# Own scan of a state space layer: the order of TensorE's pieces within a step

## The chip, the cores and the metric

The kernel runs as one program on the 8 cores of one Trainium2 chip (two dies: cores 0 to 3 and 4 to 7). The metric is the device time in microseconds (us) of the slowest core, as a median of several runs. No core waits for another, so the slowest one alone sets the time.

## What is computed

The reference is one layer on x of 4 x 4096 x 1024. It normalises x, and adds a state space branch and a gated feed-forward branch (with 4-bit blockwise quantised operands) to it. The part that matters here is the state space branch, with E = 2048 channels and 16 states:

```python
x = _rmsnorm(resid, norm_w)
skip = x @ skip_w.T
x = silu(_causal_depthwise_conv(x @ in_w.T, conv_w, conv_b))
A = -exp(A_log)
delta = softplus(x @ wd1.T @ wd2.T + wd2_b)
Bm, Cm = x @ wb.T, x @ wc.T
# for each token t, channel e, state n:
h[e, n] = exp(delta[t, e] * A[e, n]) * h[e, n] + delta[t, e] * x[t, e] * Bm[t, n]
y[t, e] = sum_n h[e, n] * Cm[t, n]
y = (y + x * W_D) * silu(skip)
out = resid + y @ out_w.T
```

## The kernel before

Two cores share one of the 4 sequences. The even cores take its first 21 tiles of 128 tokens, the odd cores the other 11. The feed-forward branch, the projections and the convolution come first on every core. The odd cores then need the state that the first 21 tiles leave behind, which they work out for themselves in a stage of their own (prefix_state). The last large stage of both kinds is `scan_own`, which the change touches, and a short `project_out` follows it.

`scan_own` cuts the core's own tokens into chunks of 7 tiles (896 tokens): three chunks on the even cores, and one of 7 and one of 4 tiles (512 tokens) on the odd cores. For each chunk it goes over 16 groups of 128 channels. One group of one chunk is called a **block** here, `w` in the code; an even core has 48 blocks, an odd core 32. A block has 16 **steps**, one per state, `n` in the code (`k = 16 w + n` runs on). In step n:

- ScalarE (ACT) makes `s_ab` = exp(delta * A), line 1801;
- TensorE (PE) makes u(n) = delta * x * B in `s_psu`, line 1618 (`make_u`): 14 small products of 64 columns (8 in the chunk of 512 tokens), from the turned operand `s_dxT`;
- VectorE (DVE) scans `s_hb` = `s_ab` * h + u along the tokens, line 1839;
- GpSimd (POOL) multiplies with C into `s_hcb`, line 1880;
- TensorE adds the product of four steps earlier into `s_psy`, line 1628 (`sum_y`).

`s_psu` has two buffers, so u(n) waits for the end of scan n-2, and scan n waits for u(n). `s_ab`, `s_hb` and `s_hcb` have four.

Each engine has its list written out by hand, and takes it strictly in that order. Between the steps stand the pieces that are made once in a block. On TensorE: `low_delta` for the coming block (steps 1 and 4, line 1579), `open_y` (step 5, line 1637), the product for silu(skip) in four pieces of four matmuls (`skip`, line 1656), two groups of transposes for the coming block (`turned`, steps 12 and 14, line 1605), and, in 14 blocks of each chunk but the first, three pieces of the output projection of an earlier chunk (`output`, steps 11, 13 and 15, line 1669). On ScalarE: `seed` (step 6), the delta of the coming block (`grow`, steps 5 and 8, and `delta`, step 8), `take_skip`, which moves the first half of the skip product out of its PSUM bank `s_pso` (line 1752), `high` (step 11, line 1735), `take_skip` for the second half (step 12), `silu` (step 13, line 1757), which changes ScalarE's function table and has the exponential behind it change it back, and `evict` (step 15 and step 1 of the coming block, line 1744), which moves the transposes out of the bank `s_psz`. On GpSimd: `product` (step 5, line 1855) and `low_term` (step 8, line 1861). On VectorE: `gate` for the block before (step 3, line 1812), and `add_residual` (step 0, line 1817).

The waits that bind these pieces:

- both halves of the skip product use `s_pso`: the second half waits for `take_skip` of the first;
- both groups of transposes use `s_psz`: the second group, ahead of u(14), waits for the first `evict`, which stands behind the exponential of step 14 on ScalarE;
- an exponential of step n waits for the end of scan n-4.

Of the kernel before, what the change touches and what calls it, by code (L numbers as in the profile page):

```python
# [40 lines left out]
def build_nc():  # L41
# [1340 lines left out]
    def scan_own(NO, first, oww, late):  # L1382
# [77 lines left out]
        def width(w):  # L1460
            return chunks[w // ET][1]

        def part(w, h):

            nt = width(w) // 128
            n0 = (nt + 1) // 2
            return (0, n0) if h == 0 else (n0, nt - n0)
# [13 lines left out]
        with nc.Block() as blk:  # L1481
# [89 lines left out]
            def _(pe):  # L1571
# [69 lines left out]
                def skip(pe, w, h, k0):  # L1641

                    if k0 == 0:
                        if h == 1:
                            pe.wait_ge(s_sk.sem, 3 * w + 1)
                        else:
                            pe.wait_ge(s_kw[w % 2].sem, 16 * (w // 2 + 1))
                            if w % ET == 0:
                                pe.wait_ge(s_xr.sem, 16 * (w // ET + 1))
                            if w - 1 in piece_at:  # L1650
                                pe.wait_ge(o_sum.sem, piece_at[w - 1] + 1)
                            elif w > 0:
                                pe.wait_ge(s_sk.sem, 3 * w - 1)
                    t0, nt = part(w, h)
                    for kd in range(k0, k0 + 4):
                        mi = pe.matmul(ps_o[:, 0:nt * 128], skw[w % 2][:, kd, :], xrc[:, t0:t0 + nt, kd, :],  # L1656
                                       start=(kd == 0), stop=(kd == 7))
                    if k0 == 4:
                        mi.then_inc(s_kp.up())
# [17 lines left out]
                for k in range(U * NS + 4):  # L1677
                    w, n = k // NS, k % NS
                    if k < U * NS:
                        if w + 1 < U and n in (1, 4):  # L1680
                            low_delta(pe, w + 1, n // 4)
                        if w + 1 < U and n in (12, 14):
                            turned(pe, w + 1, n // 14)
                        if n == 5 and w > 0:
                            open_y(pe, w)
                        if n in (6, 7, 9, 10):
                            skip(pe, w, n // 9, 4 * (n % 3 == 1))
                        if w in piece_at and n in (11, 13, 15):
                            output(pe, piece_at[w], *{11: (0, 5), 13: (5, 11), 15: (11, ET)}[n])
                        make_u(pe, w, n)  # L1690

                    upto = k - 4
                    if w > 0 and n == 4 and k < U * NS:
                        upto -= 1
                    while summed <= upto:
                        sum_y(pe, summed)
                        summed += 1

            @blk.scalar
            def _(act):  # L1700
# [26 lines left out]
                def delta(act, w):  # L1727
                    d = dtile[w % 2][:, 0:width(w)]
                    act.activation(out=d, in_=d, func=AF.Ln, bias=1.0)._wait_ge(
                        s_ex.sem, ex_before(w + 1) - 1).then_inc(s_ex.up())  # L1730
# [41 lines left out]
                for k in range(U * NS):  # L1772
                    w, n = k // NS, k % NS
                    col = w % ET * NS + n
                    if n == 1 and w > 0:
                        evict(act, w, 1)
                    if n == 5 and w + 1 < U:
                        grow(act, w + 1, 0)
                    if n == (6 if w else 2):
                        seed(act, w)  # L1780
                    if n == 8 and w + 1 < U:
                        grow(act, w + 1, 1)
                        delta(act, w + 1)
                    if n == 9:
                        take_skip(act, w, 0)
                    if n == 11 and w + 1 < U:
                        high(act, w + 1)
                    if n == 12:
                        take_skip(act, w, 1)
                    if n == 13:  # L1790
                        silu(act, w)
                    if n == 15 and w + 1 < U:
                        evict(act, w + 1, 0)
                    if k >= 4:
                        act.wait_ge(s_h.sem, k - 3)
                    if 4 <= k < (NCK - 1) * ET * NS + 4:
                        p = k - 4
                        pc, pw = p % (ET * NS), width(p // NS)
                        act.activation(out=h0_sb[:, pc:pc + 1], in_=hb[p % 4][:, pw - 1:pw],  # L1799
                                       func=AF.Copy).then_inc(s_c.up())  # L1800
                    act.activation(out=ab[k % 4][:, 0:width(w)], in_=dtile[w % 2][:, 0:width(w)], func=AF.Exp,  # L1801
                                   scale=A_sb[:, col:col + 1])._wait_ge(
                                       s_ex.sem, ex_before(w + 1)).then_inc(s_a.up())
# [206 lines left out]
```

## Time and profile before

| what | us |
|---|---|
| median of 3 runs | 2871.32 |
| lowest and highest of them | 2867.16 and 2872.96 |
| span of the profiled execution, slowest core (core 2) | 2901.5 |
| spans of cores 4, 5, 6, 7 in it | 2860.7, 2859.3, 2862.8, 2865.0 |
| spans of cores 0, 1, 3 in it | 2867.6, 2876.4, 2886.8 |
| scans on core 2 (768 of 128 x 896) | 1529.6 busy, 2060 ns each |
| products of line 1880 on core 2 (768) | 1425.2 busy, 1889 ns each |

The profile gives each instruction's start and duration, what an engine waited for before it, and the clock granted to TensorE. The execution's own time stands in the profile only as the span of its slowest core, 2901.5 us, which is 30.2 us above the median of the runs; the cores of the other die are within 12.1 us below the median. `PE` is TensorE's matmuls, `PEld` its weight loads.

### The profile page before, as it was taken

The numbers are of one execution on the slowest core, as the hardware profiler recorded it, in microseconds if no ns is written. First come the engines' busy times: TensorE is split into PE (matmuls) and PEld (weight loads), VectorE is DVE, ScalarE is ACT, GpSimd is POOL, SyncE is SP. The second block draws the span as 40 slices with busy tenths as digits, with TensorE's granted clock in tenths as the row PEclk, the third lists the DMA queues.
The fourth block names the chain that finished last, engine by engine and source line by source line (L and its number), as shares of the span: only waits on it lengthen the run. The fifth ranks groups of instructions, "written<-read, shape, count | busy, mean of one in ns | idle before, by whom it ended". The sixth has DMA issues, their size and how long they took to land. (4 is left out here: it accounts for less than half of the span.)

```text
span 2901.5 us, 56647 instructions; the slowest of 8 cores (2859.3 to 2901.5 us)
## 1 busy us (share of the span) xinstructions
PE 2207.0 (76%) x19743; PEld 1174.2 (40%) x19743; DVE 2506.8 (86%) x1899; ACT 1991.8 (69%) x2867; POOL 2386.9 (82%) x1674
## 2 busy tenths in 40 slices
PE   1278889999899898477776667777777677777777
PEld 1234444455444444244443334444444344444433
DVE  7888886899556688599999999999999999999991
ACT  7866663676323455688888878888888777777760
POOL 6777775677555356799999999999999999999990
PEclk9988887999999999689889988888888888899988
DMA  6634534788544533831111144222111612222204
GB/s 227 207 119 176 178 135 149 230 298 291 176 148 163 211 122 147 205 93 33 28 28 28 28 106 95 75 58 57 56 57 57 158 53 63 78 57 56 57 29 157
DMA packets 204082, 339.88 MB, mean 117 GB/s; under 512 B 56675, under 2 KB 114454, under 8 KB 203798
## 3 DMA queue, kind: packets, MB, share of 16 engines
q1 hardware_dynamic: 203798, 336.17, 37.3%
q8 instruction: 168, 2.75, 0.4%
q14 instruction: 116, 0.95, 0.1%
HBM read 234.06 MB, written 102.07 MB: 116 GB/s over the span
## 5 line engine op out<-in xcount | busy, mean ns | idle before, releaser
L1839 DVE TENSOR_TENSOR_SCAN s_hb<-s_ab,h_sb,s_psu 128x896 f32<-128x896 f32 x768 | 1529.6, 2060 | 64.9 <-PE s_psu L1618 56.7
L1880 POOL TENSOR_TENSOR s_hcb<-s_hb,s_Crep 128x896 bf16<-128x896 f32 x768 | 1425.2, 1889 | 26.4 <-DVE s_hb L1839 17.2
L1801 ACT ACTIVATE s_ab<-s_dt,A_sb 128x896 f32<-128x896 f32 x768 | 784.7, 1031 | 51.4 <-DVE s_hb L1839 50.8
L1618 PE MATMUL s_psu<-s_Bd,s_dxT 128*128 128x64 bf16 x10752 | 486.7, 201 | 334.0 <-DVE s_hb L1839 312.1
L1618 PEld LDWEIGHTS s_psu<-s_Bd,s_dxT 128*128 128x128 bf16 x10752 | 425.7, 103 | 600.6 <-issue 576.1
L1628 PE MATMUL s_psy<-s_hcb,eye_sb 128*128 128x512 bf16 (+1 forms) x1536 | 466.0, 396 | 53.2 <-POOL s_hcb L1880 51.5
L450 POOL TENSOR_TENSOR w_x<-w_x,w_sml 128x1024 f32<-128x1024 f32 (+1 forms) x152 | 281.1, 1849 | 157.8 <-DVE w_sml L524 150.3
L494 DVE SCALAR_TENSOR_TENSOR w_x<-w_big,w_x 128x1024 f32<-128x1024 f32 (+1 forms) x304 | 348.5, 1146 | 22.2 <-ACT w_big L731 16.7
L443 POOL TENSOR_TENSOR w_q<-w_x,w_sml 128x1024 bf16<-128x1024 f32 (+1 forms) x152 | 281.1, 1849 | 49.5 <-DVE w_x L494 46.2
L559 PE MATMUL f_psg<-wall,f_xq 128*128 128x448 bf16 (+1 forms) x1008 | 246.3, 392 | 52.8 <-ACT f_h L686 52.1
L565 PE MATMUL f_psu<-wall,f_xq 128*128 128x448 bf16 (+1 forms) x1008 | 237.4, 382 | 4.6 <-DVE w_x L501 4.6
L731 ACT ACTIVATE w_big<-w_x 128x1024 f32<-128x1024 f32 (+1 forms) x152 | 150.1, 987 | 111.1 <-DVE w_x L494 106.7
L1656 PE MATMUL s_pso<-s_xrc,s_skw 128*128 128x512 bf16 (+1 forms) x768 | 211.3, 404 | 9.3 <-DMA s_xrc<-sxo 9.3
L518 DVE TENSOR_REDUCE w_sml<-w_x 128x64 f32<-128x1024 f32 (+1 forms) x152 | 176.8, 1163 | 8.9 <-DMA w_x<-wg 4.5
L596 PE MATMUL w_pst<-eye_sb,w_q 128*128 128x128 bf16 x1158 | 103.6, 240 | 103.8 <-ACT wall L679 62.5
L679 ACT ACTIVATE f_hqT<-w_pst 128x896 bf16<-128x896 bf16 (+1 forms) x63 | 59.8, 949 | 169.2 <-PE w_pst L596 169.2
L579 PE MATMUL f_psd<-wall,f_hqT 128*128 128x512 bf16 x630 | 163.4, 405 | 7.9 <-DVE f_r L510 7.9
L559 PEld LDWEIGHTS f_psg<-wall,f_xq 128*128 128x128 bf16 x1008 | 98.3, 103 | 169.1 <-issue 118.9
L896 PE MATMUL c_psx<-wall 128*128 128x512 bf16 (+1 forms) x768 | 158.2, 361 | 10.7 <-DMA wall<-sxo 10.7
L510 DVE TENSOR_TENSOR f_r<-f_psd,f_r 128x512 f32<-128x512 f32 x84 | 57.8, 689 | 124.2 <-PE f_psd L579 124.0
L565 PEld LDWEIGHTS f_psu<-wall,f_xq 128*128 128x128 bf16 x1008 | 101.9, 102 | 123.9 <-issue 63.7
L1799 ACT ACTIVATE h_sb<-s_hb 128x1 f32<-128x1 f32 x512 | 98.2, 192 | 73.8 <-DVE s_hb L1839 73.7
(116 smaller groups left out, 2940.9 us busy)
## 6 DMA issues: line engine op xcount, KB each, us to landing
racc<-f_r SPq DMA_DIRECT2D x63, 512.0 KB, 5.7
w_xl<-x_own SPq DMA_DIRECT2D x42, 512.0 KB, 4.8
f_r<-racc SPq DMA_DIRECT2D x42, 512.0 KB, 6.4
sxc<-c_xc SPq DMA_DIRECT2D x48, 448.0 KB, 2.7
s_xct<-sxc SPq DMA_DIRECT2D x48, 448.0 KB, 4.8
f_xq<-sxq SPq DMA_DIRECT2D x63, 256.0 KB, 5.6
s_ymt<-sym SPq DMA_DIRECT2D x28, 512.0 KB, 6.1
s_skw<-sskw SPq DMA_DIRECT2D x48, 256.0 KB, 4.9
```

The lines of the kernel that those rows point to most:

```text
L443: pool.tensor_tensor(wq[c % 3][:, :width(c)].rearrange("p (m k) -> p m k", k=16), x3(c), spread(c, 0), ALU.mult)._wait_ge(w_rd.sem, 2 * (c ...
L450: pool.tensor_tensor(x3(c), x3(c), spread(c, 1), ALU.mult)._wait_ge(w_rc.sem, c + 1).then_inc(w_dv.up())
L494: return v.scalar_tensor_tensor(x, b, BIG + 4.0, x, ALU.max, op)
L518: v.tensor_reduce(scale(r, 0), x3(r), axis=AX.X, op=ALU.max, apply_absolute_value=True).then_inc(w_mx.up())
L559: mi = pe.matmul(ps_g[:, :sl], x[:, kd, :], gu[:, 0, kd, s * sl:(s + 1) * sl], start=(kd == 0), stop=(kd == 7))
L565: mi = pe.matmul(ps_u[k % 2][:, :sl], x[:, kd, :], gu[:, 1, kd, s * sl:(s + 1) * sl], start=(kd == 0), stop=(kd == 7))
L1618: mi = pe.matmul(ps_u[k % 2][:, tb * 64:(tb + 1) * 64], dxT[w % 2][:, tb, :], Bd[:, n, tb % 2, tb // 2, :], start=True, stop=True)
L1628: mi = pe.matmul(ps_y[:, c0:c0 + cw], eye_sb[:], hcb[k % 4][:, c0:c0 + cw], start=False, stop=(n == NS - 1))
L1656: mi = pe.matmul(ps_o[:, 0:nt * 128], skw[w % 2][:, kd, :], xrc[:, t0:t0 + nt, kd, :], start=(kd == 0), stop=(kd == 7))
L1801: act.activation(out=ab[k % 4][:, 0:width(w)], in_=dtile[w % 2][:, 0:width(w)], func=AF.Exp, scale=A_sb[:, col:col + 1])._wait_ge(s_ex.sem ...
L1839: v.tensor_tensor_scan(hb[k % 4][:, 0:width(w)], ab[k % 4][:, 0:width(w)], ps_u[k % 2][:, 0:width(w)], h0_sb[:, col:col + 1], ALU.mult, AL ...
L1880: pool.tensor_tensor(hcb[k % 4][:, 0:wd], hb[k % 4][:, 0:wd], Crep[:, n, 0:wd], ALU.mult)._wait_ge(s_h.sem, k + 1).then_inc(s_hc.up())
```

## The change

On TensorE `make_u` of a step goes ahead of that step's skip and output pieces, and the four skip pieces stand in steps 7, 8, 9 and 10 in place of 6, 7, 9 and 10. The first and second piece make the first half, the other two the second half, as before. The transposes of steps 12 and 14, `open_y` and `low_delta` keep their place ahead of `make_u`. On ScalarE the first `take_skip` goes from step 9 to step 10. No instruction is added or removed.

```diff
@@ tensor, inside step n of block w
                         if n == 5 and w > 0:
                             open_y(pe, w)
-                        if n in (6, 7, 9, 10):
-                            skip(pe, w, n // 9, 4 * (n % 3 == 1))
+                        make_u(pe, w, n)
+                        if n in (7, 8, 9, 10):
+                            skip(pe, w, n // 9, 4 * (n % 2 == 0))
                         if w in piece_at and n in (11, 13, 15):
                             output(pe, piece_at[w], *{11: (0, 5), 13: (5, 11), 15: (11, ET)}[n])
-                        make_u(pe, w, n)
@@ scalar, inside step n of block w
-                    if n == 9:
+                    if n == 10:
                         take_skip(act, w, 0)
```

## Rows read from the trace of the kernel before

**Rows 1.** The view of the cores: span and mean granted clock.

```profile
core 6: 2862.8 us, clock 0.912
core 7: 2865.0 us, clock 0.845
```

**Rows 2.** Scans (line 1839) of core 6: VectorE's idle time ahead of them, times.

```profile
  PE s_psu L1618: 61.3, 59
```

**Rows 3.** Core 6, VectorE busy (count), clock, DMA: 15 blocks of chunks 0, 1, 2.

```profile
1191.47:1696.34 504.87, 490.44 (x257) 0.88 0.17 46
1732.46:2244.42 511.96, 498.40 (x270) 0.85 0.23 65
2279.90:2789.90 510.00, 496.96 (x269) 0.91 0.20 56
```

**Rows 4.** Core 7, the same: 15 blocks of 896 tokens, 14 of 512.

```profile
1945.64:2446.63 500.99, 490.33 (x257) 0.90 0.16 43
2475.71:2797.47 321.76, 288.24 (x253) 0.85 0.24 74
```

**Rows 5.** Core 6, block 24, VectorE: steps 3 to 5, steps 6 to 15, residual.

```profile
1978.30 6.02 DVE L1839 TENSOR_TENSOR_SCAN s_hb<-s_ab,h_sb,s_psu 128x896 f32<-128x896 f32 x3
1985.20 19.82 DVE L1839 TENSOR_TENSOR_SCAN s_hb<-s_ab,h_sb,s_psu 128x896 f32<-128x896 f32 x10 [0.89 <-PE s_psu L1618]
2004.94 0.66 DVE L1817 TENSOR_TENSOR s_rp<-s_pso,s_rp 128x512 f32<-128x512 f32 x1
```

**Rows 6.** The same block, TensorE: start, us, instruction.

```profile
1982.71 1.84 PE L1656 MATMUL s_pso<-s_xrc,s_skw 128*128 128x512 bf16 x4
1984.39 0.57 PE L1618 MATMUL s_psu<-s_Bd,s_dxT 128*128 128x64 bf16 x14
...
1989.40 0.57 PE L1618 MATMUL s_psu<-s_Bd,s_dxT 128*128 128x64 bf16 x14 [0.37 <-DVE s_hb L1839]
...
1990.18 0.81 PE L1656 MATMUL s_pso<-s_xrc,s_skw 128*128 128x384 bf16 x4
...
1999.44 0.49 PE L1605 MATMUL s_psz<-eye_sb,s_hl 128*128 128x128 bf16 x6 [0.55 <-ACT s_dxT L1744]
1999.78 0.57 PE L1618 MATMUL s_psu<-s_Bd,s_dxT 128*128 128x64 bf16 x14
```

**Rows 7.** The same block, ScalarE: second half of skip, first eviction of transposes.

```profile
1991.04 0.49 ACT L1752 ACTIVATE s_skt<-s_pso 128x384 f32<-128x384 f32 x1 [0.29 <-PE s_pso L1656]
...
1998.19 1.00 ACT L1744 ACTIVATE s_dxT<-s_psz 128x1024 bf16<-128x1024 bf16 x1
```

**Rows 8.** Core 6, block 6, GpSimd, from step 5 on.

```profile
1372.29 2.08 POOL L1855 TENSOR_TENSOR s_dxt<-s_dt,s_xct 128x896 f32<-128x896 f32 x1 [0.23 <-ACT s_dt L1729]
...
1379.88 1.89 POOL L1861 TENSOR_TENSOR s_hl<-s_dxt,s_hl 128x896 bf16<-128x896 f32 x1
1381.73 11.12 POOL L1880 TENSOR_TENSOR s_hcb<-s_hb,s_Crep 128x896 bf16<-128x896 f32 x6
```

**Rows 9.** Core 2, block 40 (last chunk), ScalarE: as rows 7.

```profile
2576.94 0.49 ACT L1752 ACTIVATE s_skt<-s_pso 128x384 f32<-128x384 f32 x1 [0.50 <-PE s_pso L1656]
...
2583.81 1.00 ACT L1744 ACTIVATE s_dxT<-s_psz 128x1024 bf16<-128x1024 bf16 x1
```

**Rows 10.** Core 6, block 0, TensorE: the first skip piece.

```profile
1168.40 1.87 PE L1656 MATMUL s_pso<-s_xrc,s_skw 128*128 128x512 bf16 x4 [11.33 <-DMA s_xrc<-sxo]
```

**Rows 11.** Core 7, block 24 of 512 tokens: VectorE's scans of steps 6 and 14.

```profile
2644.81 1.28 DVE L1839 TENSOR_TENSOR_SCAN s_hb<-s_ab,h_sb,s_psu 128x512 f32<-128x512 f32 x1 [0.71 <-PE s_psu L1618]
...
2656.13 1.28 DVE L1839 TENSOR_TENSOR_SCAN s_hb<-s_ab,h_sb,s_psu 128x512 f32<-128x512 f32 x1 [0.80 <-PE s_psu L1618]
```

**Rows 12.** The same block, ScalarE: second half of skip.

```profile
2649.02 0.38 ACT L1752 ACTIVATE s_skt<-s_pso 128x256 f32<-128x256 f32 x1 [0.34 <-PE s_pso L1656]
```

**Rows 13.** Core 6, block 24: busy of PE, PEld, DVE, ACT, POOL, clock, DMA.

```profile
1974.10:1984.30 10.20, 8.17 (x59) 3.81 (x57) 10.20 (x6) 7.61 (x13) 10.12 (x6) 0.50 0.48 125
1984.30:2004.80 20.50, 16.91 (x217) 9.81 (x218) 19.61 (x11) 18.95 (x31) 20.01 (x12) 1.00 0.10 37
```

## Prediction, made before the changed kernel was run

> **What bounds the kernel now.** I read the view of the cores first, because two kinds of core run here and only the slowest counts. Core 6 (even) and core 7 (odd) end within 2.2 us of each other [rows 1]: neither kind has room, and a gain must come on both. The slowest core of this execution, core 2, is 30 us above the median of the runs; its scan stage starts some 40 us late and is no longer than core 6's, so I work from cores 6 and 7, which are within 9 us of the median, and set their change upon the median, 2871.3 us.
>
> Next, what VectorE waits for ahead of its scans: 61.3 us for u from TensorE, 59 times, on core 6 [rows 2]. That is all the change could win there. Some of it lies in the first block of a chunk, where loads are late; the rest is a habit. Block 24, a typical one of chunk 1, shows it [rows 5, 6]: skip piece 6 stands ahead of u(6), runs at 1.84 us for four matmuls of 512 columns because the clock is at its lower level until 1984.3 [rows 13], and so u(6) starts at 1984.39, ends at 1984.96, and scan 6 starts at 1985.20 (0.24 behind it) instead of 1984.24. Ten scans take 19.82 us, so one costs (19.82 - 2.05)/9 = 1.974 us. The block loses 0.96 us (0.89 of idle time and 0.07 of overlap).
>
> A block takes 504.87/15 = 33.66 us in chunk 0 of core 6, 511.96/15 = 34.13 in chunk 1 and 510.00/15 = 34.00 in chunk 2 [rows 3]; on core 7 it takes 500.99/15 = 33.40 us, and 321.76/14 = 22.98 with 512 tokens [rows 4].
>
> The other bound is GpSimd. Six products take 11.12 us, so (11.12 - 1.89)/5 = 1.846 each, sixteen 29.54; `product` and `low_term` add about 2.04 and 1.85 [rows 8]. Sum 33.43 us: no block of 896 tokens can be shorter for long. In chunk 0 the blocks are near that, in chunks 1 and 2 there are 0.7 and 0.6 us to win.
>
> **The change, step by step, in block 24.** Step 6 on TensorE is left with u(6), which can start at the end of scan 4. The wait of 0.96 us is gone: scan 6 at 1984.24, and the others every 1.974 behind it. In the warm part (clock 1.00 from 1984.3 on [rows 13]) a step of u, a skip piece and `sum_y` is about 0.41 + 0.87 + 0.37 = 1.65 us, less than 1.974, so steps 7 to 10 put no new wait on u. A piece behind u(n) also fills time in which TensorE would wait for scan n-1. All this speaks for the change.
>
> What it costs is the time at which the skip product is ready. Before, piece 10 stood ahead of u(10): it started 0.78 us behind u(9) [rows 6], ended at 1990.99, and ScalarE took it at 1991.04 [rows 7], before scan 8 had ended (1985.20 + 2 x 1.974 + 2.05 = 1991.20). Now it stands behind u(10), which waits for scan 8. Scan 8 would end at 1984.24 + 2 x 1.974 + 2.05 = 1990.24; u(10) starts 0.18 later (as u(9) does behind scan 7, 1985.20 + 1.974 + 2.05 = 1989.22 to 1989.40), the piece 0.40 behind u, and lasts 0.81: 1991.63, and ScalarE takes it at 1991.68. That is 0.64 later than before, although all scans up to here are 0.96 earlier.
>
> Behind that `take_skip` stands a chain without a gap. On ScalarE: the exponential of step 12, the change of table and silu, the change back, exponentials 13 and 14, and the first `evict`: from 1991.04 to 1998.19 + 1.00 = 1999.19, 8.15 us [rows 7]. TensorE's second group of transposes waits for it (1999.44) and stands ahead of u(14) (1999.78 to 2000.35) [rows 6]; with 0.24 scan 14 may start at 2000.59. It did start at 1985.20 + 8 x 1.974 = 2000.99: 0.40 us of slack. Now the chain ends 0.64 later, 2001.23. Scan 14 wants to start at 1984.24 + 15.79 = 2000.03. So **a wait of 1.20 us appears ahead of scan 14**, in place of the 0.96 ahead of scan 6, and the block is 0.24 us longer. Queued behind this wait on TensorE are u(14), `sum_y` and the last output piece; VectorE waits for the first, GpSimd for VectorE. The exponential of step 13 (ready 0.1 us ahead of scan 13 by the same count) is close to a wait but not in one. SP's queue and the transfers are not touched, and no DMA moves.
>
> The first `take_skip` (step 10 now) waits for piece 8, ready at 1986.19 + 0.20 + 0.40 + 0.87 + 0.05, some 1.7 us behind scan 6; the exponentials 10 and 11 behind it end before 1991.5 and are not what binds.
>
> **The sum.** A block without any of the two waits is 34.14 - 0.96 = 33.18 us with the residual (0.66 less 0.08 of overlap [rows 5]), 32.60 without. With 1.20 it becomes 34.38 and 33.80.
>
> - Chunk 0, even core: 33.80 against 33.66, 15 blocks: +2.1 us. Odd core: against 33.40: +6.0.
> - Chunk 1, even: 34.38 against 34.13, 15 blocks: +3.7.
> - Chunk 2: no carries are copied on ScalarE, and the chain from `take_skip` to the end of `evict` is 2583.81 + 1.00 - 2576.94 = 7.87 us [rows 9], 0.28 shorter. The wait is 0.92, the block 34.10 against 34.00: +1.5.
> - Chunk 1, odd core (512 tokens): scan 6 waits 0.71 [rows 11], which goes. But piece 7, still at the lower clock, then holds u(8) by about 0.4, and the last piece is ready about 0.2 later than at 2649.02 [rows 12]. There the chain to u(14) binds already: scan 14 waits 0.80 [rows 11], 7.11 us behind that `take_skip`. It goes 0.2 later, and a short wait ahead of scan 15, behind an output piece, goes. Bounds -0.3 and +0.6 a block; I take +0.15, near the lower end since the same chain binds before and after: 14 blocks, +2.1.
> - First block of the scan: piece 6 waits 11.33 us for a load and holds u(6) until 1170.1 [rows 10]. Now scans 6 and 7 run in that wait, and piece 7 takes its place. The whole 3.9 us don't come through, as the chain behind the last piece binds here too; it moves forward by 2.0. -2.0 on both kinds.
> - The last block turns nothing for a coming one, so it gains its 0.9 (0.3 on the odd core).
>
> Even core: -2.0 + 2.1 + 3.7 + 1.5 - 0.9 = +4.4. Odd core: -2.0 + 6.0 + 2.1 - 0.3 = +5.8. One term has no row: TensorE now stands idle for some 1.5 us ahead of the transposes instead of 0.55 [rows 6], which may cost clock. Where it does, transposes and u(14) take twice their 0.34 and up to 0.95 instead of 0.57 (about +0.72 us). Lower bound nothing, upper bound every block, +32 us. The clock stays at 1.00 through the gap of 0.55 us [rows 13], and the work before the new gap is dense; I take one block in twenty, +1.5 us. The forecast is +7: **2878 us** (0.2% slower).
>
> A rule of the Trainium skill speaks against that small term. The trace has six transposes in 0.49 us and u(14) in 0.57, in a stretch at 1.00 throughout [rows 6, 13]. The page "TensorE: Matmul & The Clock Gate", section "Part 4: PE-mode transpose", says that a transpose doesn't count as a busy TensorE for the clock in the way that a matmul does. By it the light stretch ahead of u(14) would be the new wait and the transposes together, and the forecast would be that of rival 2, 2889. The row shows only that the clock outlasts a shorter gap, so it doesn't decide.
>
> **Rivals.**
> 1. *The chain behind the skip product isn't binding* (faster). If ScalarE has 1.2 us to spare between step 10 and `evict`, the wait at step 6 is won. It decides where the last piece is ready less than 0.6 us behind the end of scan 8, or where the chain is under 6.9 us. The even core wins up to 33.43 against 34.13 and 34.00, 19 us, and 4 at its head; the odd one only its head and some 0.5 us in each short block, about 11 us together, and sets the end: 2860. For it: ScalarE is busy for 18.95 of 20.50 us only [rows 13]. Against it: the chain spans the same 8.15 us in which its operations are back to back [rows 7].
> 2. *The wait costs clock* (slower). As above: in a third of the 45 blocks of an even core 15 x 0.72 = +11 upon the +7, 2889; in all, +32, about 2905. For it: the clock does fall to 0.50 in each block of chunk 1 [rows 13]. Against it: at that place it falls after the lightest steps of the block.
> 3. *Nothing moves*: GpSimd's 33.43 us and waits traded one for one hide it, 2871, within 5 us.
>
> **Chances.** The wait moves to scan 14, +1 to +12 us: 0.62, about half of it above +0.2%. Rival 1: 0.14. Rival 2: 0.14. Rival 3: 0.10. A measurement of this kernel can tell some 0.2% (5.7 us) from no change. Slower by more: 0.34 + 0.14 = 0.48; within: 0.27 + 0.09 = 0.36; faster by more: 0.16. The range reaches from rival 1 to rival 2: 2862 to 2892; that of the likeliest case alone is 2872 to 2884.
>
> **What would show it.** In the changed trace scans of step 6 wait for nothing outside the first blocks of the chunks; scans of step 14 wait 0.9 to 1.2 us for u in nearly all blocks of 896 tokens; ahead of it the transposes wait for ScalarE's `evict` for about 1.5 us instead of 0.55; ScalarE waits at both `take_skip` longer than now (0.29 us at the second). Blocks take 33.8, 34.4, 34.1 us on core 6. It would be wrong if scan 14 doesn't wait and blocks of chunk 1 come to 33.5 us, or if u(14) runs at the lower clock.

## The result and the profile after

| | before | after |
|---|---|---|
| median of the runs made together, us | 2871.05 (7 runs) | 2885.34 (7 runs) |
| ratio after / before, 95% interval | | 1.0045 [1.0032, 1.0059] |

The changed kernel is slower by 0.45%, about 13 us. The interval leaves no doubt of the sign; the forecast was 2878, so it held the sign and about half of the size. A few executions of either kernel were disturbed (up to 2992 and 3021 us); the ratio, here and below, leaves such runs out.

The cores of the profiled execution after the change, as in [rows 1]: span and granted clock. The slowest is core 2 with 2882.4 us.

```profile
core 6: 2876.3 us, clock 0.909
core 7: 2872.3 us, clock 0.843
```

Core 6 is 13.5 us longer than in [rows 1], core 7 7.3 us. The same two cores carry the comparison. Core 6 first: what VectorE waits for ahead of its scans, in us and times, after the change (compare [rows 2]).

```profile
  PE s_psu L1618: 47.8, 39
  ACT s_ab L1801: 21.9, 14
```

The waits put down to u are shorter in total than before (47.8 against 61.3 us), and still the kernel is slower. Such a sum mixes first blocks and others, and it can name the wrong one: a wait is put down to whatever the profile saw end last. In block 5 it names `s_ab` for scan 14. ScalarE's exponential of step 14 and the scan (start, us, instruction, idle time):

```profile
1352.78 1.03 ACT L1801 ACTIVATE s_ab<-s_dt,A_sb 128x896 f32<-128x896 f32 x1
...
1356.76 2.08 DVE L1839 TENSOR_TENSOR_SCAN s_hb<-s_ab,h_sb,s_psu 128x896 f32<-128x896 f32 x1 [1.48 <-ACT s_ab L1801]
```

That exponential had ended at 1353.81, but u(14) ended at 1356.51 (its row stands under "Chunk 0" below), 0.25 ahead of the scan. All twelve waits of scan 14 that are put down to `s_ab` on core 6 end 0.18 to 0.25 us behind the end of u(14): 20.3 of the 21.9 us belong to u as well, and the waits for u come to some 68 us, not 47.8. Cut by step, the picture is plain. This table adds up VectorE's idle time ahead of the scans of core 6 by the step, from the starts and durations in the trace (us, 16 blocks each; step 8 is nearly all in the first block, where a load is late):

| kernel, chunk | step 6 | step 8 | step 12 | step 14 |
|---|---|---|---|---|
| before, 0 | 23.60 | 0.00 | 0.35 | 0.92 |
| before, 1 | 13.15 | 1.65 | 0.26 | 0.39 |
| before, 2 | 11.66 | 0.00 | 0.00 | 0.00 |
| after, 0 | 0.00 | 9.08 | 1.39 | 22.78 |
| after, 1 | 0.00 | 0.47 | 4.00 | 13.84 |
| after, 2 | 0.00 | 1.85 | 0.18 | 12.20 |

The wait has gone from scan 6 to scan 14. What that does to the blocks is seen in the windows of core 6: VectorE busy (count), clock, DMA share, GB/s. They are 15 blocks of chunk 0, 15 of chunk 1 and 14 of chunk 2; the first two answer to [rows 3].

```profile
1188.69:1704.47 515.78, 490.89 (x257) 0.86 0.17 45
1740.36:2257.35 516.99, 499.66 (x271) 0.88 0.23 65
2294.95:2771.24 476.29, 465.62 (x253) 0.89 0.20 59
```

And core 7, 15 blocks of 896 tokens and 14 of 512, as in [rows 4]:

```profile
1945.09:2456.78 511.69, 490.83 (x256) 0.85 0.15 42
2486.01:2805.58 319.57, 285.60 (x253) 0.87 0.23 75
```

| us | first block | chunk 0, 15 blocks | chunk 1 | chunk 2, 14 blocks |
|---|---|---|---|---|
| core 6 before, a block | 47.40 | 33.66 | 34.13 | 34.13 |
| core 6 after | 45.21 | 34.39 | 34.47 | 34.02 |
| core 6, difference in all | -2.2 | +10.9 | +5.0 | -1.5 |
| core 7 before | 46.66 | 33.40 | 22.98 (512 tokens) | |
| core 7 after | 48.67 | 34.11 | 22.83 | |
| core 7, difference in all | +2.0 | +10.7 | -2.2 | |

Core 6 loses 12.2 us in these blocks, core 7 10.5; core 7's span grew by 7.3 only, and the other 3.2 lie outside the blocks of the table (its `scan_own` starts 2.6 us earlier than before). The larger part of the loss is chunk 0, on both kinds of core.

**Block 24 again**, now from 1981.12 on (before from 1971.39), to be laid beside [rows 5]. VectorE's scans 3 to 15: start, us, instruction, idle time and what ended it. The gate and the residual, which stand among the instructions, are left out.

```profile
1988.03 17.84 DVE L1839 TENSOR_TENSOR_SCAN s_hb<-s_ab,h_sb,s_psu 128x896 f32<-128x896 f32 x9
2006.03 4.05 DVE L1839 TENSOR_TENSOR_SCAN s_hb<-s_ab,h_sb,s_psu 128x896 f32<-128x896 f32 x2 [0.16 <-POOL s_hcb L1880]
2010.92 4.05 DVE L1839 TENSOR_TENSOR_SCAN s_hb<-s_ab,h_sb,s_psu 128x896 f32<-128x896 f32 x2 [0.83 <-PE s_psu L1618]
```

Nine scans in a row, 3 to 11, where three and a wait stood before; then scan 12 waits 0.16 us for GpSimd (its product is now the one that is late), and scan 14 starts at 2010.92, 29.80 us into the block. TensorE in that block, as [rows 6]:

```profile
2000.10 0.57 PE L1618 MATMUL s_psu<-s_Bd,s_dxT 128*128 128x64 bf16 x14 [0.37 <-DVE s_hb L1839]
2000.51 0.82 PE L1656 MATMUL s_pso<-s_xrc,s_skw 128*128 128x384 bf16 x4
...
2009.77 0.50 PE L1605 MATMUL s_psz<-eye_sb,s_hl 128*128 128x128 bf16 x6 [1.14 <-ACT s_dxT L1744]
2010.10 0.57 PE L1618 MATMUL s_psu<-s_Bd,s_dxT 128*128 128x64 bf16 x14
```

The last skip piece starts 0.41 behind u(10), ends at 2001.33, and the transposes wait 1.14 us for `evict` where they waited 0.55. ScalarE between the two, as [rows 7]:

```profile
1997.79 0.60 ACT L1752 ACTIVATE s_skt<-s_pso 128x512 f32<-128x512 f32 x1 [1.29 <-PE s_pso L1656]
...
2001.36 0.49 ACT L1752 ACTIVATE s_skt<-s_pso 128x384 f32<-128x384 f32 x1
...
2002.89 1.28 ACT L1757 ACT_TABLE_LOAD   x1
2004.18 0.95 ACT L1757 ACTIVATE s_skt<-s_skt 128x896 f32<-128x896 f32 x1
2005.24 1.28 ACT L1801 ACT_TABLE_LOAD   x1
...
2008.51 1.00 ACT L1744 ACTIVATE s_dxT<-s_psz 128x1024 bf16<-128x1024 bf16 x1
```

From the second `take_skip` to the end of `evict` there are 2009.51 - 2001.36 = 8.15 us, to the hundredth what stood there before. One more reading here matters later: the second `take_skip` shows no wait in brackets. ScalarE came to it with its list all but full.

**Chunk 0** is where the profile departs from the forecast. Of the 15 blocks of core 6 there, eight last 34.39 to 34.47 us, four 33.75, and the other three 34.55, 34.56 and 36.43 (the last of the chunk). Block 5 is one of the first sort, block 6 one of the second; TensorE's rows of block 5:

```profile
1354.96 0.80 PE L1605 MATMUL s_psz<-eye_sb,s_hl 128*128 128x128 bf16 x6 [1.38 <-ACT s_dxT L1744]
1355.56 0.95 PE L1618 MATMUL s_psu<-s_Bd,s_dxT 128*128 128x64 bf16 x14
...
1389.36 0.49 PE L1605 MATMUL s_psz<-eye_sb,s_hl 128*128 128x128 bf16 x6 [1.37 <-ACT s_dxT L1744]
1389.69 0.57 PE L1618 MATMUL s_psu<-s_Bd,s_dxT 128*128 128x64 bf16 x14
```

The first two lines are block 5, the last two block 6. The wait is the same; the six transposes and u(14) take 0.80 and 0.95 in the one and 0.49 and 0.57 in the other. The windows around them (busy time of PE, PEld, DVE, ACT, POOL, then the granted clock, DMA share, GB/s) say why: 0.50, which is 1.2 GHz, against 1.00, which is 2.4.

```profile
1350.00:1353.60 3.60, 1.86 (x31) 1.05 (x27) 3.44 (x3) 3.57 (x6) 3.60 (x3) 0.99 0.00 0
1353.60:1357.00 3.40, 2.04 (x22) 1.67 (x23) 1.92 (x2) 3.40 (x7) 3.40 (x3) 0.50 0.02 5
1388.00:1391.40 3.40, 1.95 (x38) 1.54 (x38) 2.57 (x2) 3.40 (x7) 3.40 (x3) 1.00 0.00 0
```

The wait of block 5 begins at 1354.96 - 1.38 = 1353.58, and from there on the clock is at 0.50: it fell as the wait began, not in its course. In block 10 it is the same and in block 1 it falls ahead of the wait; in the other seven long blocks 0.2 to 0.9 us of the wait had passed. And a wait of this length isn't new in chunk 0. TensorE in block 5 of the kernel before, in a stretch at 1.00:

```profile
1353.80 0.50 PE L1605 MATMUL s_psz<-eye_sb,s_hl 128*128 128x128 bf16 x6 [1.36 <-ACT s_dxT L1744]
```

### The profile page after: what moved, and what is told of

The parts are those of the page before. It is cut to its first block and busy times, and to the rows that moved or that the text cites. A ratio compares the mean times of both kernels' runs of the same rounds, so it can differ in the third digit from the quotient of the medians.

```text
span 2882.4 us, 56333 instructions; the slowest of 8 cores (2871.7 to 2882.4 us)
## 1 busy us (share of the span) xinstructions
PE 2124.2 (74%) x19429; PEld 1169.5 (41%) x19743; DVE 2505.6 (87%) x1899; ACT 1990.2 (69%) x2867; POOL 2389.0 (83%) x1674
## 5 line engine op out<-in xcount | busy, mean ns | idle before, releaser
L1801 ACT ACTIVATE s_ab<-s_dt,A_sb 128x896 f32<-128x896 f32 x768 | 784.8, 1031 | 41.4 <-DVE s_hb L1839 40.6
L1618 PE MATMUL s_psu<-s_Bd,s_dxT 128*128 128x64 bf16 x10752 | 512.1, 206 | 303.1 <-DVE s_hb L1839 278.4
L1618 PEld LDWEIGHTS s_psu<-s_Bd,s_dxT 128*128 128x128 bf16 x10752 | 446.1, 106 | 586.7 <-issue 568.5
L1628 PE MATMUL s_psy<-s_hcb,eye_sb 128*128 128x384 bf16 (+1 forms) x1372 | 448.7, 412 | 66.3 <-POOL s_hcb L1880 56.2
L559 PE MATMUL f_psg<-wall,f_xq 128*128 128x448 bf16 (+1 forms) x989 | 221.7, 367 | 54.9 <-ACT f_h L686 53.2
L565 PE MATMUL f_psu<-wall,f_xq 128*128 128x448 bf16 (+1 forms) x1006 | 225.7, 368 | 4.6 <-DVE w_x L501 4.6
L1628 PEld LDWEIGHTS s_psy<-s_hcb,eye_sb 128*128 128x128 bf16 x1536 | 133.7, 108 | 136.0 <-issue 80.5
L1656 PE MATMUL s_pso<-s_xrc,s_skw 128*128 128x512 bf16 (+1 forms) x768 | 183.8, 363 | 6.8 <-DMA s_xrc<-sxo 6.8
L579 PE MATMUL f_psd<-wall,f_hqT 128*128 128x512 bf16 x583 | 141.1, 379 | 20.3 <-DVE f_r L510 17.9
```

The costliest lines, as they stand in the source:

```text
L559: mi = pe.matmul(ps_g[:, :sl], x[:, kd, :], gu[:, 0, kd, s * sl:(s + 1) * sl], start=(kd == 0), stop=(kd == 7))
L565: mi = pe.matmul(ps_u[k % 2][:, :sl], x[:, kd, :], gu[:, 1, kd, s * sl:(s + 1) * sl], start=(kd == 0), stop=(kd == 7))
L1618: mi = pe.matmul(ps_u[k % 2][:, tb * 64:(tb + 1) * 64], dxT[w % 2][:, tb, :], Bd[:, n, tb % 2, tb // 2, :], start=True, stop=True)
L1628: mi = pe.matmul(ps_y[:, c0:c0 + cw], eye_sb[:], hcb[k % 4][:, c0:c0 + cw], start=False, stop=(n == NS - 1))
```

## The experiments

Ten runs, of nine kernels. The open questions were: is it the chain from the skip product to `evict` that binds; which of the two edits does it; and is it the clock that makes chunk 0 longer than the forecast.

**1. The transposes out of the way.** After the change, with the second group of transposes behind u(14):

```diff
-                        if w + 1 < U and n in (12, 14):
-                            turned(pe, w + 1, n // 14)
+                        if w + 1 < U and n == 12:
+                            turned(pe, w + 1, 0)
                         ...
                         make_u(pe, w, n)
+                        if w + 1 < U and n == 14:
+                            turned(pe, w + 1, 1)
```

> The changed kernel, with the second group of transposes behind u(14) instead of ahead of it. My theory (the late skip product delays silu, the exponentials and evict on ScalarE, and the transposes that wait for evict hold u(14)): the wait ahead of scan 14 goes, no wait comes back at step 6, and blocks of 896 tokens on core 6 fall to GpSimd's 33.4 to 33.5 us in all three chunks; ratio to the kernel before 0.992 to 0.997. Rival (TensorE is short of time as a whole from step 7 on, whichever piece is last): a wait of about the same size stays at 14 or 15 and the ratio stays at 1.003 to 1.006.

Measured: 2855.5 and 2856.3 us, where the kernel before had 2869 to 2876 (too few runs of this kernel for a ratio). The idle time ahead of scan 14 on core 6 is 0.00 in all three chunks, and what ends the scans' idle time now is GpSimd. TensorE in block 24 of core 6 (the block starts at 1969.03; start, us, instruction):

```profile
1996.44 0.57 PE L1618 MATMUL s_psu<-s_Bd,s_dxT 128*128 128x64 bf16 x14
...
1997.68 0.49 PE L1605 MATMUL s_psz<-eye_sb,s_hl 128*128 128x128 bf16 x6 [0.67 <-ACT s_dxT L1746]
```

The transposes still wait, and nobody is queued behind them but work that has time. The windows of core 6, 15 blocks each, with GpSimd's busy time in place of VectorE's:

```profile
1192.51:1695.42 502.91, 501.49 (x271) 0.89 0.17 46
1734.74:2239.14 504.40, 502.48 (x272) 0.89 0.23 66
```

Single blocks take 33.42 to 33.47 us: GpSimd's floor, counted in the prediction as 33.43. So the chain is what binds the changed kernel, and with it cut the changed kernel lies about 0.6% below the kernel before.

**2. The order alone.** The pieces behind `make_u`, but at steps 6, 7, 9 and 10 as before:

```diff
                         make_u(pe, w, n)
-                        if n in (7, 8, 9, 10):
-                            skip(pe, w, n // 9, 4 * (n % 2 == 0))
+                        if n in (6, 7, 9, 10):
+                            skip(pe, w, n // 9, 4 * (n % 3 == 1))
```

> The order alone: u ahead of the skip and output pieces, the skip pieces at steps 6, 7, 9, 10 and take_skip at step 9 as before. The last piece stands behind u(10) as in the changed kernel, so by my theory the wait of about 1.2 us ahead of scan 14 is there in full, and the ratio is that of the change, 1.003 to 1.006, with perhaps a short wait at step 7 behind the slow first piece. Rival (it is the later steps of the pieces that cost): the ratio is 1.000 or below.

Measured: ratio 1.0018 [0.9959, 1.0077], which by itself says nothing. The profile does say something. The idle time of core 6 by step is 22.27, 16.10 and 10.40 us at scan 14 in the three chunks, and the blocks are those of the changed kernel: 34.39 in chunk 0, 34.47 in chunk 1 (most of them 34.35), 34.10 in chunk 2. Two windows of core 6, VectorE busy:

```profile
1191.23:1707.10 515.87, 491.21 (x256) 0.85 0.17 45
1746.37:2263.49 517.12, 499.35 (x270) 0.88 0.23 64
```

The wait at scan 14 comes with the order, with the pieces at the old steps as at the new ones.

**3 and 4. The steps alone,** with the order of before. The same kernel was run twice; the rows are of the second run:

```diff
-                        if n in (6, 7, 9, 10):
-                            skip(pe, w, n // 9, 4 * (n % 3 == 1))
+                        if n in (7, 8, 9, 10):
+                            skip(pe, w, n // 9, 4 * (n % 2 == 0))
                         ...
                         make_u(pe, w, n)
                     ...
-                    if n == 9:
+                    if n == 10:
                         take_skip(act, w, 0)
```

> The steps alone: skip pieces at 7 to 10 and take_skip at 10, but u behind the pieces as before. By my theory the last piece stands ahead of u(10) and is ready as early against scan 8 as before the change; the wait at step 6 shrinks to some 0.5 us at step 7, the wait at 14 is 0.6 to 0.7 us, and blocks of chunk 1 take about 33.8 us: ratio 0.995 to 0.999. Rival (the steps cost, not the order): the wait at 14 is above 1 us and the ratio 1.003 or more.

> The steps alone once more (pieces at 7 to 10 ahead of u), as its first interval, 0.992 to 1.002, told nothing, and its profile had a die at a lower clock. My theory: ratio 0.996 to 0.999, waits at steps 7 and 12 to 14 of 0.3 to 0.8 us in place of that at 6. Rival: no gain at all, 1.000 or above, since output pieces ahead of u(13) then hold VectorE behind a product that is late from GpSimd.

Measured: ratios 0.9971 [0.9924, 1.0017] and 0.9963 [0.9926, 1.0001], so perhaps 0.3% faster, and neither interval leaves out no change at all. The windows of core 6 in the second, as above:

```profile
1187.17:1688.90 501.73, 490.76 (x256) 0.90 0.17 47
1726.49:2238.67 512.18, 500.24 (x270) 0.86 0.23 65
```

Chunk 0 is at 33.45, 0.2 better than before; chunk 1 mostly at 33.91 with two blocks at 35.57, so 34.15 on average, no better than the 34.13 before. The wait at scan 6 is gone without the new order, since no piece stands ahead of u(6) any more, and step 7 waits no more than 0.82 us in the whole of chunk 1; why it has the room was not taken apart. With the steps alone there is a wait at scan 13 instead (9.20 us in chunk 1, of which the profile puts 5.6 down to ScalarE and 3.6 to u), but next to none at scan 14 (0.32). The steps are at best a small gain, and with the order added it is a loss.

**5. The pieces a step earlier.** Order of the changed kernel, pieces at steps 6 to 9:

```diff
-                        if n in (7, 8, 9, 10):
-                            skip(pe, w, n // 9, 4 * (n % 2 == 0))
+                        if n in (6, 7, 8, 9):
+                            skip(pe, w, n // 8, 4 * (n % 2 == 1))
                     ...
-                    if n == 10:
+                    if n == 9:
                         take_skip(act, w, 0)
```

> The changed kernel with the four pieces one step earlier, at 6, 7, 8, 9, and take_skip at step 9. By my theory the skip product is ready one scan (1.97 us) earlier, more than the 1.2 us by which scan 14 waits, so the wait at 14 goes; u(6) is still ahead of the first piece, so none comes back at 6, at most 0.3 us at 7 while the clock is low. Blocks of 33.4 to 33.6 us on core 6, ratio 0.992 to 0.997. Rival (the wait at 14 comes from TensorE's clock or from GpSimd, not from the skip product): it stays, ratio above 1.001.

Measured: ratio 0.9949 [0.9889, 1.001]. The wait at scan 14 is not gone: 14.35, 8.48 and 0.98 us in the three chunks, and chunk 0 settles at 34.13. The ratio lies inside the expected range, but its reason, a wait that goes, is a miss. ScalarE in block 24 of core 6 shows why (start, us, instruction, idle time):

```profile
1983.09 0.60 ACT L1752 ACTIVATE s_skt<-s_pso 128x512 f32<-128x512 f32 x1 [1.26 <-PE s_pso L1656]
...
1987.50 0.47 ACT L1752 ACTIVATE s_skt<-s_pso 128x384 f32<-128x384 f32 x1
```

and TensorE's first and last piece of the same block:

```profile
1979.55 1.85 PE L1656 MATMUL s_pso<-s_xrc,s_skw 128*128 128x512 bf16 x4
...
1985.26 0.81 PE L1656 MATMUL s_pso<-s_xrc,s_skw 128*128 128x384 bf16 x4
```

The last piece was done at 1986.07, and ScalarE took it at 1987.50 without having waited for it. It had been behind since the *first* `take_skip`, which waited 1.26 us for the first half; its first piece ran at the lower clock (1.85 us) and held the second. Between the two `take_skip` ScalarE's list has no gap. So the chain has two heads, and freeing the second alone leaves the first. The changed kernel's second `take_skip` has no wait either (block 24 above): there the two heads fall together.

**6. Filler in the hole.** Five matmuls of 512 columns into `s_pso`, a bank free at that time, behind u(13) and again ahead of the transposes of step 14, in the blocks without output pieces. They compute nothing that is used; the output is unchanged.

```diff
+                def fill(pe, w):
+                    pe.wait_ge(s_sk.sem, 3 * w + 2)
+                    for i in range(5):
+                        pe.matmul(ps_o[:], eye_sb[:], wl_sb[:].rearrange("p a k -> p (a k)")[:, 0:CH],
+                                  start=True, stop=True)
                 ...
+                        if w + 1 < U and n == 14 and w not in piece_at:
+                            fill(pe, w)
                         if w + 1 < U and n in (12, 14):
                             turned(pe, w + 1, n // 14)
                         ...
                         make_u(pe, w, n)
+                        if w + 1 < U and n == 13 and w not in piece_at:
+                            fill(pe, w)
```

> The changed kernel with work that computes nothing: in blocks without an output piece, five matmuls of 512 columns into the free bank s_pso behind u(13) and five ahead of the second transposes. Chunk 0 came out at 34.39 us a block on core 6, not 33.80; in its blocks of 34.39 the clock is at 0.50 from 27.3 us on, in those of 33.75 it is not. My theory (the light stretch ahead of the transposes costs clock, and with it 0.64 us): with the filler the clock stays at 1.00, blocks of chunk 0 take 33.7 to 33.9, and 15 blocks win some 8 us on either kind of core; chunks 1 and 2 don't move; ratio to the kernel before 1.001 to 1.003. Rival (the extra time of chunk 0 is GpSimd's or ScalarE's): blocks of 34.4 us stay, or grow by the filler's 1 us, ratio 1.004 to 1.008.

Measured: ratio 1.0031 [0.9996, 1.0066], no clear gain over the changed kernel's 1.0045. In chunk 0 of core 6, 12 of 15 blocks take 33.75 us, where the changed kernel has four. TensorE in block 5 (start, us, instruction), the block whose transposes took 0.80 above:

```profile
1352.27 1.24 PE L1664 MATMUL s_pso<-wl_sb,eye_sb 128*128 128x512 bf16 x5
1353.81 0.50 PE L1605 MATMUL s_psz<-eye_sb,s_hl 128*128 128x128 bf16 x6 [0.29 <-ACT s_dxT L1754]
1354.14 0.57 PE L1618 MATMUL s_psu<-s_Bd,s_dxT 128*128 128x64 bf16 x14
```

and blocks 1 to 8 of core 6 in one window, first in the changed kernel, then with the filler:

```profile
1188.69:1462.64 273.95, 261.81 (x137) 0.86 0.16 45
```

```profile
1190.17:1460.17 270.00, 261.62 (x137) 0.91 0.16 46
```

Eight blocks are 3.95 us shorter for no less work; only the clock differs, 0.91 against 0.86. That is the clock's price in chunk 0. What it doesn't show: the filler stands in two places, behind u(13) and so ahead of the wait, and in the wait itself, and nothing here tells which of them holds the clock. In blocks 9, 12 and 15 the clock falls earlier, 24.9 to 25.1 us into the block, and they take 34.96; on core 7 five blocks do so, and it gains next to nothing (34.09 a block against 34.11). And the gain of core 6 didn't reach its end: its chunk 0 is 5.9 us shorter than in the changed kernel, but the first blocks of chunks 1 and 2 take 40.59 and 42.80 us against 35.90 and 37.61, where u waits longer for loads of `s_Bd`. Over the kernels run here these two blocks take 34.0 to 40.6 and 35.2 to 42.8 us, so this may be scatter.

**7. Silu behind `evict`.** The changed kernel with the chain shortened on ScalarE instead:

```diff
                     # scalar, inside step n of block w
-                    if n == 13:
-                        silu(act, w)
                     ...
+                    if n == 15:
+                        silu(act, w)
```

> The changed kernel with ScalarE's silu and its two changes of table taken out of the chain: at step 15 behind the first evict instead of step 13. The skip product is as late as in the changed kernel. My theory: the chain from the second take_skip to evict is 3.6 us shorter, the wait ahead of scan 14 goes, blocks of 896 tokens take 33.4 to 33.5 us, ratio 0.992 to 0.997. Rival (it is the lateness of the pieces on TensorE itself that holds u): the wait stays and the ratio is above 1.002.

Measured: ratio 0.9916 [0.9882, 0.995], 2852.9 us: faster than both kernels. `silu` and the two table loads, 1.28 + 0.95 + 1.28 = 3.5 us, no longer stand ahead of `evict`. Idle time at scan 14 of core 6: 0.61, 0.00 and 0.00. The windows, with GpSimd's busy time:

```profile
1187.99:1690.71 502.72, 502.15 (x271) 0.90 0.17 46
1727.03:2231.85 504.82, 504.68 (x273) 0.90 0.23 66
```

GpSimd is busy for 99.9% of either stretch: this is rival 1's world, with blocks at 33.43 to 33.46. Core 7's short blocks gain too, 21.63 us against 22.83: there the same chain held scans 13 and 14, whose idle time over the chunk falls from 12.55 and 11.93 us to 0.00 and 3.54.

**8. One piece alone.** The kernel before, with only the fourth piece behind u(10):

```diff
-                        if n in (6, 7, 9, 10):
+                        if n in (6, 7, 9):
                             skip(pe, w, n // 9, 4 * (n % 3 == 1))
                         ...
                         make_u(pe, w, n)
+                        if n == 10:
+                            skip(pe, w, 1, 4)
```

> The kernel before with one piece moved: the fourth skip piece behind u(10) instead of ahead of it. The wait ahead of scan 6 stays. My theory: the product is ready 1.64 us later against the scans, 0.40 of it is slack, so a wait of 1.2 us or more is added ahead of scan 14 in each block: 35.0 to 35.9 us a block on core 6 in chunks 1 and 2, ratio 1.012 to 1.022. Rival (one piece can't matter while VectorE has waited at step 6 anyway): ratio 0.998 to 1.005.

Measured: ratio 1.0175 [1.0088, 1.0263], 2925.7 us. Blocks average 34.88, 35.39 and 35.04 us on core 6, and both waits are there: 17.19, 8.50 and 10.66 us at scan 6, and 24.49, 12.41 and 7.27 at scan 14. The average of chunk 1 lies inside the expected 35.0 to 35.9 us, but it isn't made up as expected. Nine blocks of fifteen stand between 34.35 and 34.8, about the changed kernel's, and in eight of them scan 6 waits for nothing; five stand near 37.1, and in each of these scan 6 waits 1.30 us. TensorE's first skip piece tells them apart. In block 24 it takes 1.91 us at the lower clock; in block 25, where the clock was back by then, it takes

```profile
2044.51 1.03 PE L1656 MATMUL s_pso<-s_xrc,s_skw 128*128 128x512 bf16 x4
```

So the wait at scan 6 is the price of a piece at the lower clock ahead of u(6), and it isn't there in every block. Block 24 is one of the long ones (37.15): scan 6 has waited 1.30 us, scan 8 is late by as much, the last piece and the chain behind it too, and TensorE comes to the transposes 2.32 us early:

```profile
2027.12 0.49 PE L1605 MATMUL s_psz<-eye_sb,s_hl 128*128 128x128 bf16 x6 [2.32 <-ACT s_dxT L1746]
...
2028.31 2.34 PE L1669 MATMUL s_pso<-c_oww,s_ymt 128*128 128x512 bf16 x5
2030.44 0.95 PE L1618 MATMUL s_psu<-s_Bd,s_dxT 128*128 128x64 bf16 x14
```

Then the clock is lost (window with the busy times of the five engines, clock 0.70), the output piece takes 2.34 us, u(15) comes late, and scan 15 waits 1.29 more.

```profile
2028.00:2033.60 5.60, 4.98 (x40) 2.42 (x38) 4.04 (x2) 3.66 (x6) 4.86 (x3) 0.70 0.00 0
```

One piece moved behind one u is enough to make the wait at scan 14. It costs nearly four times what the whole change does: where the wait at scan 6 comes it is handed on down the chain, and behind the longer gap the clock falls in chunk 1 too.

**9. Both cuts:** transposes behind u(14) as in the first experiment and silu as in the seventh.

> The second transposes behind u(14) and silu at step 15 together, upon the changed kernel. Blocks of 896 tokens are at GpSimd's 33.4 us with the first alone, so this adds nothing there; in the odd cores' blocks of 512 tokens the exponential of step 13 no longer waits for two changes of table, so those fall from 21.4 to some 20.9 us at GpSimd's bound (sixteen products at 1.11 and the two others 2.3). Ratio 0.992 to 0.995, an even core then being the slowest. Rival: silu at step 15 makes the exponential of step 15 or the next block late, and the ratio is above 0.996.

Measured: ratio 0.992 [0.9888, 0.9953], 2852.5 us, the same as silu alone. Blocks of core 6 average 33.56 and 33.63 us in chunks 0 and 1 (33.51 and 33.65 with silu alone), short blocks of core 7 21.62 (21.63; they were expected to fall to some 20.9, a miss). A chain that is already shorter than the engine beside it gives nothing when it is cut again.

**10. Silu behind `evict` in the kernel before,** the same edit without the change.

> The kernel before, with silu at step 15 behind evict. My theory: in blocks of 896 tokens the chain has 0.4 us of slack there, so it holds nothing, the wait of 0.9 us ahead of scan 6 stays and so do the blocks (34.1 us in chunk 1 of core 6); an even core sets the end: ratio 0.998 to 1.001. In the odd cores' short blocks, where the chain binds before too, 0.5 to 1.0 us a block is won. Rival (silu's place was the bound all along and the order of TensorE's pieces matters little): ratio 0.990 to 0.995, as with both.

Measured: 2868.5 and 2868.7 us, too few runs for a ratio, and about the time of before. The cores show two answers (span, clock):

```profile
core 6: 2863.8 us, clock 0.916
core 7: 2846.3 us, clock 0.852
```

Core 6 stays where it was in [rows 1] (2862.8), and waits at scan 6 (23.14, 11.75 and 8.94 us); core 7 is 19 us shorter, since its short blocks take 21.99 us against 22.98. The chain did not bind the even cores before, as the slack of 0.40 us in the prediction has it; it did bind the odd ones with 512 tokens. Only with the wait at scan 6 gone *and* the chain cut do both kinds of core move, and with them the time.

## Why the forecast had the sign and half of the size

**The wait moves from scan 6 to scan 14: right.** No scan of step 6 waits any more, and step 14 does in nearly every block. In block 24 the prediction has scan 14 at 2001.23, which is 29.84 us behind the block's start as counted from the gapless scans; measured are 29.80. The last piece starts 0.41 behind u(10) and lasts 0.82 (0.40 and 0.81 forecast); the chain is 8.15 us (8.15). The block takes 34.35 (34.38), as do most of chunk 1. Its single signs came out smaller: scan 14 is idle for 0.83 us where 0.9 to 1.2 was named, since 0.16 of idle time and some overlap are spent at scan 12; the transposes wait 1.14 (about 1.5); and the second `take_skip` shows no wait at all, where a longer one was named. Blocks of chunk 2 mostly take 34.01 (34.10). Blocks of chunk 0 that keep the clock take 33.75 (33.80). Over the chunks that makes +5.0 in chunk 1 (+3.7 forecast; its last block alone took 1.8 us more) and -1.5 in 14 blocks of chunk 2, where +1.5 was forecast. That +1.5 rests on a misread row: the third window of [rows 3] ends at 2789.90, where the last scan starts, so its 34.00 a block lacks that scan. The first fourteen blocks took 34.13, in turns of 33.49 and 34.77 us; against 34.13 the forecast's own 34.10 gives -0.5. Experiments 1, 2 and 7 show that it is this chain.

**Chunk 0 is the term that was mis-sized, and there one of the prediction's signs of being wrong came true: u(14) runs at the lower clock.** The forecast has +2.1 us on the even core and +6.0 on the odd; measured are +10.9 and +10.7. On core 6 the last block of the chunk took 35.29 us before and takes 36.43 now, +1.1. The other fourteen averaged (504.87 - 35.29)/14 = 33.54 before. At 33.75 each, as the four clean ones, they would give 14 x 0.21 = +2.9; the ten longer ones add 10 x 0.64 and 0.5 for their uneven lengths, +6.9. Sum 10.9. On core 7 eight blocks of fifteen are long. The 0.64 is the price in the prediction's open term (0.72 where clock is lost); the step that failed is the share, "one block in twenty", where it is ten and eight of fifteen in chunk 0 and next to none in chunks 1 and 2. I had read the clock of the gap from block 24, which is in chunk 1, and taken it for all chunks. Chunk 0 has no output pieces, so TensorE is lighter there: 351.22 us of matmuls in 515.78, against 389.83 in 516.99 in chunk 1 (the same windows of the changed kernel). Experiment 6 puts matmuls around the gap and gets the clock and the 0.64 us back in twelve of fifteen blocks of core 6. So rival 2's cost is there, in one chunk of three. Its mechanism, that the new wait takes the clock, is not shown: the clock fell as the wait began or little later, and the kernel before has a wait of 1.36 us at 1.00. What in the light stretch from step 12 on takes the clock stays open. Rival 2's own time (a third of the 45 blocks, 2889) lies 4 us above the measured one, the forecast 7 below. (Its upper figure, every block, should read 2908: 2871.3 + 4.4 + 32.)

**The transposes and the clock.** In chunk 0 the clock falls some 27.3 us into the block, ahead of the transposes, and in chunk 1 the transposes ran behind a wait of 1.14 us at 1.00 throughout and the clock stayed. So the transposes were not what took the clock, and a stretch with wait and transposes together did not take it in chunk 1. The Trainium skill's page "TensorE: Matmul & The Clock Gate", section "Part 4: PE-mode transpose", says that transposes don't count as a busy TensorE as other matmuls do; these runs don't contradict it, but its use here (the forecast would be rival 2's) came near the measured time for a reason that was the chunk's, not the transposes'.

**The first `take_skip` "not what binds": right by a hair, wrong as a reason.** The exponential of step 11 ended 20.16 us into block 24 of the changed kernel, and the second `take_skip` started at 20.24. Experiment 5 shows what that is worth: take the second head away and the first one holds the chain.

**First block: -2.0 forecast on both, -2.2 measured on core 6 and +2.0 on core 7.** The piece waits less than in [rows 10], and then u waits for another load (core 6, start, us, instruction, idle time):

```profile
1163.79 1.87 PE L1656 MATMUL s_pso<-s_xrc,s_skw 128*128 128x512 bf16 x4 [7.02 <-DMA s_xrc<-sxo]
...
1167.92 0.90 PE L1618 MATMUL s_psu<-s_Bd,s_dxT 128*128 128x64 bf16 x14 [1.52 <-DMA s_Bd<-sBd]
```

Over the kernels run here the first block of core 6 takes 42.4 to 48.0 us and that of core 7 44.6 to 50.4, also where the edit can't touch it. A term of 2 us there can't be told from this scatter, and I don't call its sign shown. The same holds for the first block of chunk 2, which took 2.1 us more on core 6 and had no term. The last block gained 1.6 us there (0.9 forecast).

**Short blocks: +2.1 forecast, -2.2 measured.** I took a value inside the bounds (-0.3 to +0.6 a block); it is -0.15. The wait at scan 6 was 11.57 us over the chunk and is 0; what came in its place at steps 12 to 14 is 14.7 us more (36.6 against 21.8), 1.6, 4.5 and 3.3 us at steps 11, 7 and 15 went as well, and 7.0 us are new at steps 0, 8 and 9.

**The odd core's 7.3 us is luck.** The forecast has +7.3 there (5.8 and 1.5 for the clock), and core 7's span grew by 7.3. But chunk 0 cost 4.7 more than its term and the first block 4.0 more, the short blocks 4.3 less, and the stage began 2.6 us earlier for no reason that the edit gives.

**Rival 1 was false as a description of this change and right as a destination.** Its 33.43 us a block and its 2860 us are what experiments 1, 7 and 9 reach (2856 and 2853), once the chain is out of the way.

## What to carry to other kernels

When a piece is moved behind something on one engine, follow its result to the engine that takes it and add up that engine's list down to the next thing that comes back: a gap-free list with little slack passes every delay through, and what is won at one step is paid at the next meeting point. A list can be late from an earlier entry already, so look at each entry's own wait before freeing one. And look at TensorE's clock in the stage where it has least to do, not in the block that was convenient to read.

## What the runs showed of the hardware beyond that

- At the end of a light stretch a gap of 1.38 us goes with a clock of 0.50 in some blocks and 1.00 in their neighbours, with the same instructions and the same wait: a fall costs 0.64 us there, and the lists of the blocks don't differ. In block 5 the clock was down when the gap began.
- With dense work ahead of it the same kind of gap (1.14 us in block 24, up to 1.75 in others of chunk 1) leaves the clock at 1.00 through the transposes and u(14). Five matmuls that compute nothing used, 1.24 us, ahead of the gap and five in it keep the clock up in 12 of 15 blocks of core 6, where 5 of 15 had it.
- The change of ScalarE's table takes 1.28 us, and the next activation starts 1.29 us behind the load's start (2002.89 and 2004.18 above). The Trainium skill's page "ScalarE: Activation LUTs", section "What ACT_TABLE_LOAD costs", has the same for the load and adds a drain of about 1.38 us to each switch; between this load and the activation behind it no run here shows one.
- VectorE's nine scans take 17.84 us, (17.84 - 2.05)/8 = 1.974 each, as in [rows 5], while TensorE's clock goes from 0.50 to 1.00 under them; all 768 scans of core 6 take 2.045 to 2.083 us.
